# The scale of the softmax's exponential: a register of ScalarE, or a column of SBUF

## The chip, the cores and the metric

The kernel runs on one core of a Trainium2 chip. The metric is device time in microseconds, lower is better. TensorE, VectorE, ScalarE and GpSimd compute, and SyncE starts transfers. Each engine works its own list of instructions in order and waits for the others at semaphores.

## The reference

One transformer layer with modulated layer norms over x of shape (2, 2048, 256): attention with 16 heads of 16 dims and low-rank adapters on all four projections, then a shared SwiGLU and a top-1 routed SwiGLU with 8 experts. Cut to what matters here:

```python
h = _layernorm(x) * (1 + ca) + sa
Q, K, V = (_lora_linear(h, W, b, A, B) for the three projections)      # (2, 2048, 16, 16)
energy = jnp.einsum('nqhd,nkhd->nhqk', Q, K) / jnp.sqrt(jnp.float32(HEAD_DIM))
attn = jax.nn.softmax(energy, axis=-1)
out = jnp.einsum('nhqk,nkhd->nqhd', attn, V)
x = x + ga * _lora_linear(out, Wo, bo, Ao, Bo)
x = x + gb * ffn(_layernorm(x) * (1 + cb) + sb)
```

So there are 2 x 16 = 32 (batch, head) pairs, each with 2048 x 2048 exponentials.

## The kernel before

Stages follow each other: projections, attention over the 32 heads, merge and residual, shared FFN, routing, routed experts. The change lies in attention, which runs from about 130 to 1306 us of the span.

A head is worked in 16 key tiles kt of 128 keys. Queries and keys were brought into the range of half precision by powers of two, found in the run from the size of the weights. `restore` [128, 1], made by VectorE during the projections, holds in every partition the one number that undoes this and divides by 4. The work per key tile is:

- TensorE, `scores` (L1293): twice two products of 512 queries into a pair of PSUM banks; the two pairs of banks take turns, so that score n waits for exponential n - 2 (`s_exp_free`).
- ScalarE, `exps` (L1435): two exponentials of 128x1024, out of a pair of banks into `prob`, which has two buffers by kt.
- TensorE, `weigh` (L1305): the product with the values for the key tile before, out of `prob` into bank 7, eight passes.
- TensorE, `max_half` (L1237): four products of a coming head (12 pairs ahead), from which the softmax's row maxima are found. They go into a ring of 3 banks, each to be emptied before its next use: a product waits for the release of the one three places before.
- VectorE, `reduce_pair` (L1372, L1369): the row maximum of each bank of the ring, 7 in two key tiles. The eighth bank is emptied by ScalarE instead, in `carry` (L1414, Relu into `step_sb`), and folded in by VectorE's next step (L1369).

TensorE's order is written out by hand and repeats every two key tiles. Call the halves of max work A0, A1, B0, B1 and the two scores s0, s1:

- odd kt: A0, weigh, A1, B0, s0, B1, s1
- even kt: A0, A1, weigh, B0, B1, s0, s1

The bank that ScalarE empties is B0 of the odd kt, so A1 of the even kt is the product that waits for it; A0 of the even kt waits for VectorE's reduction of A1 of the odd kt. ScalarE's order over two key tiles is: exponentials a and b, exponentials c and d, then `carry`. Of these c is fed by s0 of an even kt and a by s0 of an odd kt. Once in a head ScalarE has `take_turned` (L1421) too, which waits for a transpose of the negated maxima (L1266, after `negate`, L1377), and once `head_copy` (L1441). Max work ends within the last head but one; the last 41 exponentials run without it.

The exponential's scale is given by a register of ScalarE, filled once at the start of attention from partition 0 of `restore`.

Of the kernel before, what the change touches and what calls it, by code (L numbers as in the profile page):

```python
# [28 lines left out]
U32 = mybir.dt.uint32  # L29
ALU = mybir.AluOpType  # L30
ACT = mybir.ActivationFunctionType
# [152 lines left out]
def block_kernel(nc, io, out):  # L184
    with ExitStack() as ctx:
        def sem(name):
            return ctx.enter_context(nc.semaphore(name))

        ps = ctx.enter_context(nc.psum_tensor("ps", [P, 8, 512], F32))
# [41 lines left out]
        restore = held("restore", [P, 1])  # L231
# [200 lines left out]
        s_exp_free = sem("s_exp_free")  # L432
# [837 lines left out]
        def score_bank(n):  # L1270

            return 2 * (n % 2 if n < THIRD else (n - THIRD) % 3)
# [124 lines left out]
        def carry(act, g):  # L1397


            n, kt = (g - 2) // KT, (g - 2) % KT + 1  # L1400
            first, who = LEAD + 2 * (kt - 1), n + 1
            if first >= PAIRS:
                first, who = first - PAIRS, n + 2
            if g < 2 or who >= NH:
                return
            what = (who, first + 1, 0)
            bank = ps[:, ring.bank(what), :]
            if not steps_of(*what):
                return
            k = earlier(steps_of, who, first + 1)  # L1410
            act.wait_ge(s_max, ring.made(what))
            if k:
                act.wait_ge(s_ring, step_folded[k - 1])
            act.activation(step_sb[:], bank, ACT.Relu).then_inc(s_turned, 1)  # L1414

        def take_turned(act, n):

            what = (n, "turned")
            act.wait_ge(s_max, ring.made(what))
            wait(act, s_mb, n)  # L1420
            act.activation(turned_sb[:], ps[0:KT, ring.bank(what), 0:P], ACT.Copy, scale=1.0 / MAX_UNIT  # L1421
                           ).then_inc(s_turned, 1)

        def attend_scalar(act):
            act.sem_inc(s_hstore, 16)
            act.wait_ge(s_range, 7)
            exponent_scale = nc.alloc_register(act.engine, "exponent_scale")
            act.reg_load(exponent_scale, restore[0:1, 0:1].bitcast(U32))

            def exps(n, kt):  # L1430
                act.wait_ge(s_prob_free, KT * n + kt + 1)
                for half in range(2):
                    bank = score_bank(2 * KT * n + 2 * kt + half)
                    act.wait_ge(s_score, 2 * KT * n + 2 * kt + half + 1)
                    act.activation(prob[:, (kt + 1) % 2, :].rearrange("p (u c n) -> p u c n", u=2, c=2)[:, :, half, :],  # L1435
                                   ps[:, bank:bank + 2, :], ACT.Exp, scale=exponent_scale).then_inc(s_exp_free, 1)

            def head_copy(n):
                act.wait_ge(s_prob_free, AHEAD + KT * (n + 1))
                act.wait_ge(s_hstore, 16 * (n + 1))  # L1440
                act.copy(head_out[:], ps[:, 7, :]).then_inc(s_head, 1)  # L1441

            for n in range(NH):
                for kt in range(KT):
                    carry(act, KT * n + kt)
                    exps(n, kt)
                    if n and kt == 0:
                        head_copy(n - 1)
                    if n + 1 < NH and LEAD + 2 * (kt - 1) == PAIRS + TURN_AT:
                        take_turned(act, n + 1)  # L1450
            head_copy(NH - 1)
# [813 lines left out]
        @block.scalar  # L2265
        def _(act):
            setup_scalar(act)
            project_scalar(act)
            attend_scalar(act)
            merge_scalar(act)  # L2270
            shared_scalar(act)
            routed_scalar(act)
# [74 lines left out]
```

## Time and profile before

| | |
|---|---|
| median of 3 runs | 1747.44 us (1747.0 to 1748.3) |
| profiled execution, its time | 1747.44 us |
| its span | 1744.7 us |
| TensorE busy in the span | 97% |
| VectorE busy | 79% |
| ScalarE busy | 76% |
| mean granted TensorE clock | 0.997 of full speed |

The profiled execution's time is the median itself; 2.7 us of it lie outside the span. Busy shares over the whole span mix stages; the views below are taken in attention. In a row of the timeline the first two numbers are start and length in us, x is how many instructions were merged, and the bracket tells how long the engine was idle before and what released it. Matmuls and back-to-back activations overlap, so the distance between starts is shorter than the length of one.

### The profile page before, as it was taken

The numbers are of one execution on the slowest core, as the hardware profiler recorded it, in microseconds if no ns is written. First come the engines' busy times: TensorE is split into PE (matmuls) and PEld (weight loads), VectorE is DVE, ScalarE is ACT, GpSimd is POOL, SyncE is SP. The second block draws the span as 40 slices with busy tenths as digits, with TensorE's granted clock in tenths as the row PEclk, the third lists the DMA queues.
The fourth block names the chain that finished last, engine by engine and source line by source line (L and its number), as shares of the span: only waits on it lengthen the run. The fifth ranks groups of instructions, "written<-read, shape, count | busy, mean of one in ns | idle before, by whom it ended". The sixth has DMA issues, their size and how long they took to land.

```text
span 1744.7 us, 31097 instructions
## 1 busy us (share of the span) xinstructions
PE 1687.0 (97%) x11097; PEld 652.9 (37%) x11098; DVE 1374.7 (79%) x2723; ACT 1333.0 (76%) x1662; POOL 333.1 (19%) x427
## 2 busy tenths in 40 slices
PE   9999999999999999999999999999989999999997
PEld 5532222222222222222222222222217555799996
DVE  7689999999999999999999999999916422355553
ACT  5449999999999999999999999999997211344442
POOL 5525020040000000000001000001010376133332
PEclk9999999999999999999999999999999999999999
DMA  6322121121110111101322011131025633422221
GB/s 228 101 68 70 34 80 34 70 88 47 43 58 22 31 49 37 34 22 34 88 67 53 22 31 33 45 89 39 26 78 216 263 107 112 129 75 66 67 69 39
DMA packets 76510, 124.94 MB, mean 72 GB/s; under 512 B 15653, under 2 KB 49142, under 8 KB 76253
## 3 DMA queue, kind: packets, MB, share of 16 engines
q1 hardware_dynamic: 67628, 99.33, 18.1%
q0 software_dynamic: 7792, 22.57, 3.9%
q8 instruction: 77, 1.26, 0.3%
q10 hardware_dynamic: 960, 1.34, 0.3%
q14 instruction: 53, 0.43, 0.1%
HBM read 76.50 MB, written 47.21 MB: 71 GB/s over the span
## 4 chain that ended last, share of the span: by engine, by line
PE 83%; DVE 8%; ACT 5%; issue 3%; DMA 0%; POOLq 0%; POOL 0%; ACTq 0%; DVEq 0%
PE ps L1305 27%; PE ps L1237 18%; PE ps L1293 9%; PE ps L2084 8%; DVE mx L1372 7%; PE ps L1620 6%; ACT prob L1435 4%; PE ps L2107 4%; PE ps L1957 3%; PE ps L780 3%; PE ps L1650 2%; PE ps L799 2%; ACT step_sb L1414 1%; PE ps L2063 0%; PE ps L1266 0%
## 5 line engine op out<-in xcount | busy, mean ns | idle before, releaser
L1435 ACT ACTIVATE prob<-ps 128x1024 f32<-128x1024 f32 x1024 | 999.9, 1047 | 76.7 <-PE ps L1293 76.6
L1372 DVE TENSOR_REDUCE mx<-ps 128x1 f32<-128x512 f32 x1558 | 1000.7, 685 | 66.0 <-PE ps L1237 43.7
L1305 PE MATMUL ps<-prob,vs 128*32 128x512 f32 x4096 | 545.5, 605 | 4.3 <-ACT prob L1435 3.5
L1237 PE MATMUL ps<-k_high,q_high 48*128 48x512 f16 x1803 | 494.1, 384 | 22.2 <-DVE mx L1372 0.2
L1293 PE MATMUL ps<-q_high,k_high 50*128 50x512 f16 x2048 | 365.7, 382 | 1.7 <-ACT prob L1435 1.6
L1237 PEld LDWEIGHTS ps<-k_high,q_high 48*128 48x128 f16 x1803 | 125.4, 93 | 592.7 <-DVE mx L1372 408.0
L1369 DVE CUSTOM_DVE_ANT_0 step_sb<-ps,step_sb 128x512 f32<-128x512 f32 x245 | 166.8, 681 | 0.0
L1293 PEld LDWEIGHTS ps<-q_high,k_high 50*128 50x128 f16 x2048 | 98.6, 94 | 173.3 <-ACT prob L1435 166.8
L1464 POOL CAST mb<-turned_sb 16x128 f16<-16x128 f32 x32 | 9.0, 281 | 770.7 <-ACT turned_sb L1421 757.1
L1414 ACT ACTIVATE step_sb<-ps 128x512 f32<-128x512 f32 x245 | 149.9, 612 | 0.2 <-PE ps L1237 0.2
L1305 PEld LDWEIGHTS ps<-prob,vs 128*32 128x32 f32 x4096 | 80.7, 108 | 167.7 <-issue 140.2
L1979 ACT ACTIVATE sgate<-ps 128x512 f32<-128x512 f32 x32 | 19.1, 597 | 117.6 <-PE ps L1620 117.5
L2133 ACT ACTIVATE esig<-ps 128x512 f32<-128x512 f32 x39 | 23.3, 597 | 111.3 <-PE ps L2084 111.3
L2167 DVE TENSOR_TENSOR ehT<-esig,ps 128x512 f32<-128x512 f32 x39 | 26.8, 688 | 98.9 <-PE ps L2084 98.9
L1237 PE MATMUL ps<-k_step,q_high 48*128 48x512 f16 x245 | 94.8, 387 | 0.0
L1823 DVE TENSOR_TENSOR hid<-sgate,ps 128x512 f32<-128x512 f32 x32 | 22.0, 688 | 71.6 <-ACT sgate L1979 71.3
L2084 PEld LDWEIGHTS ps<-xsT,gate_w 128*128 128x128 f32 x624 | 75.7, 192 | 1.9
L2084 PE MATMUL ps<-xsT,up_w 128*128 128x128 f32 x624 | 76.1, 275 | 0.0
L2084 PE MATMUL ps<-xsT,gate_w 128*128 128x128 f32 x624 | 76.0, 275 | 0.0
L2107 PE MATMUL ps<-rdT,ehT 128*128 x312 | 73.7, 380 | 0.0
L2084 PEld LDWEIGHTS ps<-xsT,up_w 128*128 128x128 f32 x624 | 72.8, 192 | 0.0
L2227 POOL DMA_INDIRECT x_in<-x_rows,cix x39 | 37.7, 967 | 152.3 <-DVE eout L2194 110.0
(195 smaller groups left out, 1410.8 us busy)
## 6 DMA issues: line engine op xcount, KB each, us to landing
qk_parts<-parts SPq DMA_DIRECT2D x32, 256.0 KB, 2.4
k_high<-qk_parts SPq DMA_DIRECT2D x63, 128.0 KB, 2.7
head_out<-head_out_sb SPq DMA_DIRECT2D x31, 256.0 KB, 2.6
sorted_in<-zero_row POOLq DMA_DIRECT2D x13, 390.0 KB, 3.7
xs<-sorted_in SPq DMA_DIRECT2D x39, 130.0 KB
xg<-in_x SPq DMA_DIRECT2D x8, 512.0 KB, 5.5
x_rows<-xg SPq DMA_DIRECT2D x8, 512.0 KB, 5.0
n_rows<-n SPq DMA_DIRECT2D x8, 512.0 KB, 3.3
```

The source lines that it names most:

```text
L780: mm = pe.matmul(ps[:, 2 + n % 2, :], wqkv[:, o // 2, k, (o % 2) * P:(o % 2 + 1) * P], hT[g % CPB][:, k, :], start=(k == 0), stop=(k == 1))
L1237: pe.matmul(ps[:, ring.bank((n, m, u)), :], q_high[p][mine, t * P:(t + 1) * P], keys, start=True, stop=True).then_inc(s_max, 1)
L1293: mm = pe.matmul(ps[:, bank + u, :], k_high[p][mine, kt * P:(kt + 1) * P], q_high[p][mine, i * CH:(i + 1) * CH], start=True, stop=True)
L1305: mm = pe.matmul(ps[32 * j:32 * j + 32, 7, :], vs[buf(h)][:, kt, :], prob[:, (kt + 1) % 2, j * CH:(j + 1) * CH], start=(kt == 0), stop=(kt ...
L1369: dve.tensor_tensor_reduce(step_sb[:], bank, step_sb[:], 1.0, LOWEST, ALU.add, ALU.max, largest).then_inc(s_ring, 1)
L1372: dve.tensor_reduce(largest, bank, AX.X, ALU.max).then_inc(s_ring, 1)
L1414: act.activation(step_sb[:], bank, ACT.Relu).then_inc(s_turned, 1)
L1435: act.activation(prob[:, (kt + 1) % 2, :].rearrange("p (u c n) -> p u c n", u=2, c=2)[:, :, half, :], ps[:, bank:bank + 2, :], ACT.Exp, sc ...
L1620: mm = pe.matmul(ps[:, at, :], w[:, k, fc * P:(fc + 1) * P], h2T[:, k, bass.ds(g * CH, CH)], start=(k == 0), stop=(k == 1))
L1957: mm = pe.matmul(ps[:, DOWN_BANK[u] + t // 2, t % 2 * D:(t % 2 + 1) * D], hid[u][:, fc, t * P:(t + 1) * P], wdT[:, fc, :], start=(fc == 0) ...
L2084: mm = pe.matmul(ps[:, bank, fc * P:(fc + 1) * P], w[u][:, c, fc * P:(fc + 1) * P], xsT[u][:, c, :], start=(c == 0), stop=(c == 1))
L2107: mm = pe.matmul(ps[:, 6 + u, 0:D], ehT[u][:, c, :], rdT[:, bass.ds(e, 1), c, :].squeeze(1), start=(c == 0), stop=(c == FC - 1))
```

## The change

The exponential takes its scale from `restore[:, 0:1]`, a column of SBUF with one value for each partition, and no longer from a register. The register and its one load go. The values in the column are all the same, so the arithmetic is the same. Nothing else is changed: order, waits and buffers stay.

```diff
         def attend_scalar(act):
             act.sem_inc(s_hstore, 16)
             act.wait_ge(s_range, 7)
-            exponent_scale = nc.alloc_register(act.engine, "exponent_scale")
-            act.reg_load(exponent_scale, restore[0:1, 0:1].bitcast(U32))
 
             def exps(n, kt):
                 act.wait_ge(s_prob_free, KT * n + kt + 1)
@@
                     act.activation(prob[:, (kt + 1) % 2, :].rearrange("p (u c n) -> p u c n", u=2, c=2)[:, :, half, :],
-                                   ps[:, bank:bank + 2, :], ACT.Exp, scale=exponent_scale).then_inc(s_exp_free, 1)
+                                   ps[:, bank:bank + 2, :], ACT.Exp, scale=restore[:, 0:1]).then_inc(s_exp_free, 1)
```

## Rows read from the trace of the kernel before

**Rows 1.** Engines' busy time in a stretch of attention, by windows.

```profile
core 0: us, PE busy (x) PEld busy (x) DVE busy (x) ACT busy (x) POOL busy (x), PEclk, DMA share, GB/s
500.00:700.00 200.00, 194.10 (x1392) 42.63 (x1388) 189.94 (x351) 187.20 (x228) 8.33 (x20) 1.00 0.14 40
```

**Rows 2.** Waits from 300 to 1200 us: us in total, times, longest.

```profile
PEld ps L1237 <- DVE mx L1372: 307.1, 614, 0.8
...
PEld ps L1293 <- ACT prob L1435: 117.3, 363, 0.4
...
ACT prob L1435 <- PE ps L1293: 61.0, 171, 1.1
```

**Rows 3.** Timeline of two key tiles, all engines, 706 to 711 us.

```profile
706.28 0.66 PE L1293 MATMUL ps<-q_high,k_high 50*128 50x512 f16 x4
...
706.77 1.94 ACT L1435 ACTIVATE prob<-ps 128x1024 f32<-128x1024 f32 x2 [0.28 <-PE ps L1293]
...
708.60 0.60 ACT L1414 ACTIVATE step_sb<-ps 128x512 f32<-128x512 f32 x1
...
709.08 1.96 ACT L1435 ACTIVATE prob<-ps 128x1024 f32<-128x1024 f32 x2
709.25 0.10 PEld L1237 LDWEIGHTS ps<-k_high,q_high 48*128 48x128 f16 x2 [0.39 <-DVE mx L1372]
...
709.57 1.07 PE L1305 MATMUL ps<-prob,vs 128*32 128x512 f32 x8
...
710.80 0.69 PE L1293 MATMUL ps<-q_high,k_high 50*128 50x512 f16 x4
711.09 0.10 PEld L1293 LDWEIGHTS ps<-q_high,k_high 50*128 50x128 f16 x2 [0.41 <-ACT prob L1435]
```

**Rows 4.** Chain that ended last, around 709 and 1255 us: start, us, what.

```profile
708.52 0.69 DVE mx L1372
709.21 0.05 issue
709.25 0.39 PE ps L1237 x2
...
1253.95 0.23 ACT prob L1435
1254.18 0.69 issue
1254.87 1.02 ACT prob L1435
1255.89 0.50 ACT step_sb L1414
1256.43 0.39 PE ps L1237 x2
```

**Rows 5.** ScalarE's instructions by form, whole span: busy us, mean ns, then idle before.

```profile
L1435 ACT ACTIVATE prob<-ps 128x1024 f32<-128x1024 f32 x1024 | 999.9, 1047 | 76.7 <-PE ps L1293 76.6
L1414 ACT ACTIVATE step_sb<-ps 128x512 f32<-128x512 f32 x245 | 149.9, 612 | 0.2 <-PE ps L1237 0.2
L2141 ACT COPY gate_w<-rgT 128x1024 f32 x39 | 40.8, 1046 | 5.4 <-issue 2.3
L877 ACT ACTIVATE parts<-ps,bqk,unit_scale 128x512 f16<-128x512 f32 x32 | 24.7, 771 | 0.0
L2133 ACT ACTIVATE esig<-ps 128x512 f32<-128x512 f32 x39 | 23.3, 597 | 111.3 <-PE ps L2084 111.3
L1755 ACT ACTIVATE std<-mv,eps 128x4 f32<-128x4 f32 x8 | 2.4, 296 | 7.1 <-DVE mv L1729 7.0
L585 ACT ACTIVATE cS_wide<-cT 128x4 f32<-128x4 f32 x1 | 0.2, 190 | 0.0
```

**Rows 6.** ScalarE's timeline where projections end and attention begins.

```profile
128.62 0.78 ACT L875 ACTIVATE qf<-ps,bqk,unit_scale 128x512 f32<-128x512 f32 x1 [1.17 <-PE ps L780]
129.29 0.77 ACT L877 ACTIVATE parts<-ps,bqk,unit_scale 128x512 f16<-128x512 f32 x1
129.96 1.02 ACT L1435 ACTIVATE prob<-ps 128x1024 f32<-128x1024 f32 x1
...
134.78 0.60 ACT L1414 ACTIVATE step_sb<-ps 128x512 f32<-128x512 f32 x1 [0.21 <-PE ps L1237]
135.27 1.93 ACT L1435 ACTIVATE prob<-ps 128x1024 f32<-128x1024 f32 x2
```

**Rows 7.** ScalarE's timeline over the ends of a head.

```profile
715.40 0.25 ACT L1421 ACTIVATE turned_sb<-ps 16x128 f32<-16x128 f32 x1
716.53 1.94 ACT L1435 ACTIVATE prob<-ps 128x1024 f32<-128x1024 f32 x2 [0.88 <-PE ps L1293]
...
722.87 0.60 ACT L1414 ACTIVATE step_sb<-ps 128x512 f32<-128x512 f32 x1
723.35 1.96 ACT L1435 ACTIVATE prob<-ps 128x1024 f32<-128x1024 f32 x2
725.16 0.63 ACT L1441 COPY head_out_sb<-ps 128x512 f32<-128x512 f32 x1
725.62 2.01 ACT L1435 ACTIVATE prob<-ps 128x1024 f32<-128x1024 f32 x2
```

**Rows 8.** ScalarE's timeline at the end of attention.

```profile
1267.52 3.77 ACT L1435 ACTIVATE prob<-ps 128x1024 f32<-128x1024 f32 x4 [0.25 <-PE ps L1293]
...
1271.54 7.58 ACT L1435 ACTIVATE prob<-ps 128x1024 f32<-128x1024 f32 x8
...
1279.45 26.75 ACT L1435 ACTIVATE prob<-ps 128x1024 f32<-128x1024 f32 x29
```

## The prediction

> **What bounds the kernel now.** The page's first part says TensorE, but the change lengthens a ScalarE instruction, so the question is how ScalarE stands in attention. I read the windows first [rows 1]: in 200 us TensorE is busy 194.1, VectorE 189.9 and ScalarE 187.2. All three are near full, so no engine alone is the answer; the waits between them are. They come next [rows 2]: TensorE waits for VectorE's reductions (614 times) and for exponentials (363 times), ScalarE waits for scores (171 times). Each waits for each, which is the sign of a loop through several engines. The timeline of one turn of two key tiles gives the loop [rows 3], and the chain says which part of it decided [rows 4].
>
> **The loop.** s0 of an even key tile starts at 706.28 and feeds exponential c at 706.77. Then ScalarE runs without a gap: c, d, the Relu of `carry` at 708.60, which ends at 709.20. That frees the ring's bank for A1, and TensorE goes on at 709.25 with A0 and A1, weigh at 709.57, B0 and B1, and s0 again at 710.80 [rows 3]. The loop is 710.80 - 706.28 = 4.52 us. The other road to 709.25 goes through VectorE: its reduction of A1's bank runs 708.52 to 709.21 [rows 4]. So the Relu is done 0.01 us before the reduction that the profile names as releaser. The chain names VectorE here, but at 1253.95 to 1256.43 it runs through c, d and the Relu [rows 4]. The two roads are equal within some hundredths.
>
> A second road: exponential b ends at 709.08 + 1.96 = 711.04, and s1 of the even key tile is released by it at 711.09 [rows 3], 0.29 after s0, where the two could follow closer (s0 and s1 take about 0.2 each, estimated from 4 products in 0.69 with 0.38 for the last). From s0 at 706.28 over c, d, Relu, a, b to that s1 is one turn and 0.29 us; it too consists of ScalarE's work end to end.
>
> **What the change does.** It removes one register load, at the start of attention. ScalarE's exponential begins there at 129.96, 0.67 behind the projection's last activation, as that one is behind the one before it (129.29 - 128.62 = 0.67) [rows 6]. The load shows nowhere; I cost its going at 0 (hidden in the activation that runs; without cover some tenths of a microsecond, once).
>
> It adds to each of 1024 exponentials the reading of a column of 128 values. The trace before has no exponential with a column. Nearest rows:
> - Length, 128x512 out of PSUM: 771 ns with bias and scale columns, 597 to 612 without [rows 5]: 159 to 174 for two, 80 to 87 for one.
> - Length, 128x4: 296 with one (`eps`) and 190 without [rows 5]: 106, though for other functions.
> - Distance of starts, 128x512, back to back: 0.67 with two columns [rows 6], 0.48 to 0.49 without (709.08 - 708.60 [rows 3], 135.27 - 134.78 [rows 6]): 0.18 to 0.19 for two, 0.09 to 0.095 for one. So the reading isn't hidden behind the instruction before.
>
> I take 0.09 us for the exponential, in length and in distance alike; bounds are 0.08 and 0.106.
>
> ScalarE: Activation LUTs of the Trainium skill, section "What ACT_TABLE_LOAD costs", puts each column operand at about 93 ns. By the distances the trace agrees within 3 ns, by the lengths of 128x512 one lies 6 to 13 ns below. With 0.093 in place of 0.09 the sum below would come out 1.5 us later.
>
> Does the register cost anything that now goes? The exponential takes 1047 ns; a copy of the same 128x1024 without a register takes 1046 [rows 5]. The distance of two exponentials is (26.75 - 1.04) / 28 = 0.918 [rows 8], that behind a 512-wide Relu 0.48: 0.43 for 512 columns more, so 0.05 fixed in each. I take 0.
>
> **The sum, by place.** Attention with max work has 245 turns (the Relu runs 245 times [rows 5]), 8 to a head, 30.6 heads.
> 1. An ordinary turn, 6 of 8. The loop holds the distances c to d and d to Relu: 2 x 0.09 = 0.18. Of this 0.01 to 0.03 is the Relu's present lead over the reduction; I take 0.02 off: +0.16. The second road holds c, d, a, b's length: 4 x 0.09 = 0.36 in two turns, also 0.18 a turn. Both give the same. What is late next: A1, then weigh, and s0; VectorE too, since it gets its banks late, so its reduction doesn't become the bound. ScalarE's spare time (c starts 706.77, b started about 0.92 after a, so about 1.32 behind b instead of 0.92: 0.40) would hold 4 x 0.09 = 0.36 if only its load counted; the loop doesn't let it, for the spare time lies ahead of c, where ScalarE waits for s0.
> 2. The turn with `head_copy`, 1 of 8. From the Relu at 722.87 over a, b, the copy, c, d to the next Relu ScalarE has no idle time [rows 7]: 4 x 0.09 = +0.36.
> 3. The turn with the transpose, 1 of 8. ScalarE is idle 0.88 before 716.53 [rows 7], since TensorE waits for VectorE's negated maxima. That hides 0.18: 0. Without this cover it would be 0.18.
> Per head 6 x 0.16 + 0.36 + 0 = 1.32; times 30.6: 40.4 us.
> 4. The last 4 + 8 + 29 = 41 exponentials run back to back with no max work [rows 8]: 41 x 0.09 = 3.7 us.
> After attention nothing changes. The sum is 1747.44 + 40.4 + 3.7 = 1791.5 us; the profiled execution's time equals the median of the runs, so no correction is due. By the span it would be 1744.7 + 44.1 = 1788.8.
>
> Bounds: with 0.08 and 0.05 of lead in item 1, (6 x 0.11 + 0.32) x 30.6 + 3.3 = 33.3, so 1781. With 0.106, no lead and nothing hidden in item 3, (7 x 0.212 + 0.424) x 30.6 + 4.3 = 62.7, so 1810.
>
> **Rivals.**
> - *Spare time absorbs it.* If the Relu had a lead of 0.18 or more over the reduction in most turns, and b's end as much slack before s1, ordinary turns would cost nothing: 0.36 x 30.6 + 3.7 = 14.7, so 1762. For it: ScalarE's load of 4.52 - 0.40 + 0.36 = 4.48 still fits the turn, and the chain goes mostly through VectorE. Against it: 709.20 against 709.21 [rows 3, 4].
> - *Only an exposed exponential pays.* If the column were read while the exponential before still runs, only c, which starts an idle ScalarE, would pay: (0.09 - 0.02) x 6 x 30.6 = 12.9, so 1760. The 0.67 of rows 6 speaks against it; for it, that is a pair of two columns and half as long.
> - *Everything is serial.* If the loop took all four exponentials in a turn, 245 x 0.36 + 3.7 = 91.9, so 1839. It needs ScalarE to lose its 0.40 of spare time; nothing in rows 3 asks for that.
> - *Not slower.* The register may cost the exponential something in issue or reading that the comparison with a copy out of SBUF doesn't show. From a register cost of 0.09 on, the change is no loss: 1747. With 0.13 the 0.04 saved would be lost in ordinary turns to the reduction, which is as late, and count in items 2 and 4: 0.16 x 30.6 + 1.6 = 6.5, so 1741. The 1047 against 1046 speaks against both.
>
> **How the numbers follow.** Forecast case 0.66 (1781 to 1810), the two that land near 1761 together 0.17, serial 0.06, no change 0.06, faster 0.03, between serial and forecast the rest. Predicted: 1791.5. Left out of the range are serial, no change and faster, 0.15 together; so the range goes from 1758, just under the two near 1761, to 1810. A difference under 0.2% (3.5 us) isn't told from no change in this kernel. Slower 0.91, within 0.2% 0.06, faster 0.03.
>
> **What would show it.** Exponentials of 1.13 to 1.14 us in the mean and back-to-back ones 1.01 apart; ScalarE busy 92 us more in total; a turn of 4.68 to 4.70 in place of 4.52, with the same order and the wait of A1 put down to the Relu; the copy's turn 0.36 longer; the last 29 exponentials in about 29.4 us in place of 26.75; merge and FFN as long as before, only later. I'd be wrong in the price if exponentials are not 0.09 longer, and in the loop if they are and the turn grows by under 0.1 or over 0.25.

## The result and the profile after

The changed kernel takes 1797.36 us (median of 4 runs, 1796.91 to 1797.86), the kernel before 1747.22 on the same chip. The ratio is 1.0287, with a 95% interval of 1.027 to 1.0305: 50.1 us slower, where 44.1 was forecast. The profiled execution was a long one of its kind, 1800.91 us with a span of 1799.1, so of times in it only attention is compared. In what follows a turn is the distance from one Relu of `carry` to the next.

First the busy time in the stretch of [rows 1], in the same order of columns (TensorE, its weight loads, VectorE, ScalarE, GpSimd, clock, DMA):

```profile
500.00:700.00 200.00, 189.96 (x1331) 41.10 (x1327) 182.16 (x338) 193.99 (x219) 7.20 (x18) 1.00 0.12 36
```

TensorE and VectorE do less in 200 us than before (1331 products in place of 1392), ScalarE is busy for 6.8 us more. The granted clock is 1.00 as before: the clock has no part in it. By form, for [rows 5]:

```profile
L1433 ACT ACTIVATE prob<-ps,restore 128x1024 f32<-128x1024 f32 x1024 | 1088.1, 1131 | 39.0 <-PE ps L1293 24.2
L1414 ACT ACTIVATE step_sb<-ps 128x512 f32<-128x512 f32 x245 | 147.8, 603 | 0.0
```

The exponential has a new operand in its name, `restore`, and takes 1131 ns in place of 1047: +84 ns. Its idle time went from 76.7 to 39.0 us. So 88 us of work was added, 38 of it filled idle time, and the rest, 50, is the new time. The waits from 300 to 1200 us, for [rows 2]:

```profile
PEld ps L1237 <- DVE mx L1372: 247.6, 406, 0.8
...
PEld ps L1293 <- ACT prob L1433: 165.4, 350, 0.7
...
DVE mx L1372 <- PE ps L1237: 77.1, 232, 0.6
...
ACT prob L1433 <- PE ps L1293: 17.2, 28, 0.9
...
PEld ps L1237 <- ACT step_sb L1414: 4.4, 24, 0.2
```

TensorE's waits for exponentials grew from 117.3 to 165.4 us, ScalarE's named waits for scores fell from 61.0 to 17.2. VectorE, which waited 29 us for TensorE's products before, waits 77. One turn on ScalarE, for [rows 3]:

```profile
718.57 4.35 ACT L1433 ACTIVATE prob<-ps,restore 128x1024 f32<-128x1024 f32 x4
722.81 0.60 ACT L1414 ACTIVATE step_sb<-ps 128x512 f32<-128x512 f32 x1
723.29 4.32 ACT L1433 ACTIVATE prob<-ps,restore 128x1024 f32<-128x1024 f32 x4
727.50 0.60 ACT L1414 ACTIVATE step_sb<-ps 128x512 f32<-128x512 f32 x1
...
732.22 0.60 ACT L1414 ACTIVATE step_sb<-ps 128x512 f32<-128x512 f32 x1
...
736.90 0.60 ACT L1414 ACTIVATE step_sb<-ps 128x512 f32<-128x512 f32 x1
```

The turn is (736.90 - 722.81) / 3 = 4.70 in place of 4.53. Over all 184 ordinary turns of each trace the mean is 4.714 in place of 4.539: +0.175. Four merged exponentials look like solid work, but 1.13 and three distances of 1.00 are 4.13, not 4.32: about 0.2 us between b and c is still spare. ScalarE is not the bound by its load. The chain in the same place shows the part of the prediction's second road that runs over ScalarE:

```profile
720.52 1.29 DVE mx L1372 x2
...
721.82 1.11 ACT prob L1433
722.92 0.03 ACT step_sb L1414
722.95 0.34 issue
723.29 2.14 ACT prob L1433 x2
725.43 0.05 issue
725.47 0.39 PE ps L1293 x2
```

It goes from d over the Relu, a and b to s1, which TensorE starts 0.05 us after the end of b. Ahead of d it names VectorE's reduction and not c, as that reduction ended just when d began; but no exponential waits for VectorE in the kernel's code (`exps` waits for `s_prob_free` and `s_score`, both raised by TensorE). So the chain doesn't show s0 and c.

The ends of a head, for [rows 7]:

```profile
708.41 0.60 ACT L1414 ACTIVATE step_sb<-ps 128x512 f32<-128x512 f32 x1
...
710.88 0.61 ACT L1439 COPY head_out_sb<-ps 128x512 f32<-128x512 f32 x1
...
713.35 0.65 ACT L1414 ACTIVATE step_sb<-ps 128x512 f32<-128x512 f32 x1
...
740.30 2.12 ACT L1433 ACTIVATE prob<-ps,restore 128x1024 f32<-128x1024 f32 x2 [0.68 <-PE ps L1293]
742.31 0.60 ACT L1414 ACTIVATE step_sb<-ps 128x512 f32<-128x512 f32 x1
```

The Relus around the same places in the kernel before:

```profile
713.12 0.60 ACT L1414 ACTIVATE step_sb<-ps 128x512 f32<-128x512 f32 x1
...
718.35 0.60 ACT L1414 ACTIVATE step_sb<-ps 128x512 f32<-128x512 f32 x1
...
727.44 0.68 ACT L1414 ACTIVATE step_sb<-ps 128x512 f32<-128x512 f32 x1
```

The copy's turn takes 713.35 - 708.41 = 4.94 in place of 727.44 - 722.87 = 4.57 (+0.37). The transpose's turn takes 742.31 - 736.90 = 5.41 in place of 718.35 - 713.12 = 5.23 (+0.18), though 0.68 us of idle time is left in it. The means of the 30 turns of either kind are 4.940 in place of 4.575 and 5.426 in place of 5.252. Last the end of attention, for [rows 8]. The last row there stops at the edge of the window that was asked for: the kernel before has 30 exponentials in this place too, and not 29, and its last two are this line:

```profile
1304.99 2.12 ACT L1435 ACTIVATE prob<-ps 128x1024 f32<-128x1024 f32 x2
```

The changed kernel's 30 are this one:

```profile
1327.29 30.32 ACT L1433 ACTIVATE prob<-ps,restore 128x1024 f32<-128x1024 f32 x30
```

(30.32 - 1.13) / 29 = 1.007 from start to start, in place of 0.918: +0.089. The last exponential ends at 1357.61, before at 1307.11: 50.5 us later, which is the whole of the change. Attention began 1.5 us earlier in this trace (128.44 in place of 129.96), so by itself it grew by 52.0 us.

### The profile page after: what moved, and what is told of

Read it like the earlier page. It is cut to its first block, busy times and chain, and to the rows that moved or that the text cites. A ratio compares the mean times of both kernels' runs of the same rounds, so it can differ in the third digit from the quotient of the medians.

```text
span 1799.1 us, 31096 instructions
## 1 busy us (share of the span) xinstructions
PE 1715.8 (95%) x11097; PEld 651.0 (36%) x11098; DVE 1374.8 (76%) x2723; ACT 1423.3 (79%) x1662; POOL 332.5 (18%) x427
## 4 chain that ended last, share of the span: by engine, by line
PE 51%; ACT 26%; DVE 14%; issue 8%; DMA 0%; POOLq 0%; DVEq 0%; POOL 0%; ACTq 0%
ACT prob L1433 24%; DVE mx L1372 12%; PE ps L1305 12%; PE ps L2082 8%; PE ps L1237 8%; PE ps L1618 6%; PE ps L1955 3%; PE ps L780 3%; PE ps L1293 3%; PE ps L2105 3%; PE ps L1648 2%; PE ps L799 1%; ACT step_sb L1414 1%; PE ps L1266 0%; PE ps L622 0%
## 5 line engine op out<-in xcount | busy, mean ns | idle before, releaser
L1433 ACT ACTIVATE prob<-ps,restore 128x1024 f32<-128x1024 f32 x1024 | 1088.1, 1131 | 39.0 <-PE ps L1293 24.2
L1305 PE MATMUL ps<-prob,vs 128*32 128x512 f32 x4096 | 545.5, 605 | 7.1 <-ACT prob L1433 6.0
L1237 PE MATMUL ps<-k_high,q_high 48*128 48x512 f16 x1803 | 504.3, 384 | 20.8 <-DVE mx L1372 0.2
L1293 PE MATMUL ps<-q_high,k_high 50*128 50x512 f16 x2048 | 387.1, 382 | 25.6 <-ACT prob L1433 2.3
L1237 PEld LDWEIGHTS ps<-k_high,q_high 48*128 48x128 f16 x1803 | 127.0, 93 | 569.8 <-DVE mx L1372 347.1
L1293 PEld LDWEIGHTS ps<-q_high,k_high 50*128 50x128 f16 x2048 | 98.3, 94 | 243.0 <-ACT prob L1433 236.4
L1305 PEld LDWEIGHTS ps<-prob,vs 128*32 128x32 f32 x4096 | 80.6, 108 | 172.0 <-issue 152.9
L1237 PE MATMUL ps<-k_step,q_high 48*128 48x512 f16 x245 | 94.7, 386 | 0.0
L2225 POOL DMA_INDIRECT x_in<-x_rows,cix x39 | 37.7, 967 | 156.8 <-DVE eout L2192 114.1
```

The lines of the kernel that those rows point to most:

```text
L1237: pe.matmul(ps[:, ring.bank((n, m, u)), :], q_high[p][mine, t * P:(t + 1) * P], keys, start=True, stop=True).then_inc(s_max, 1)
L1293: mm = pe.matmul(ps[:, bank + u, :], k_high[p][mine, kt * P:(kt + 1) * P], q_high[p][mine, i * CH:(i + 1) * CH], start=True, stop=True)
L1305: mm = pe.matmul(ps[32 * j:32 * j + 32, 7, :], vs[buf(h)][:, kt, :], prob[:, (kt + 1) % 2, j * CH:(j + 1) * CH], start=(kt == 0), stop=(kt ...
```

## The experiments

Twelve kernels, each beside the kernel before on the same chip (its medians were 1745.57 for the first four, 1745.05 for the next four and 1746.03 for the last four). As this median differs by up to 2 us from chip to chip, runs of different groups are compared by what they take over the kernel before beside them. The first four ask what is paid and where.

**A constant as scale.**

```diff
-            exponent_scale = nc.alloc_register(act.engine, "exponent_scale")
-            act.reg_load(exponent_scale, restore[0:1, 0:1].bitcast(U32))
...
-  ps[:, bank:bank + 2, :], ACT.Exp, scale=exponent_scale)
+  ps[:, bank:bank + 2, :], ACT.Exp, scale=2.0 ** -10)
```

Expected: 

> The exponential's scale is the constant 2^-10 written into the instruction, the register and its load are gone; the rest is the kernel before. Theory (a register costs nothing, the column alone is paid): 1747, exponentials of 1047 ns. Rival (a register costs something too, and the column is dearer by that much than it looks): each 0.01 us of register cost takes at least 0.4 us off in the tail and up to 5 us off in all, so 1740 or less if it costs 0.015 us or more, and exponentials under 1040 ns.

Measured 1746.38, ratio 1.0005 [0.9995, 1.0014]. The form's row:

```profile
L1433 ACT ACTIVATE prob<-ps 128x1024 f32<-128x1024 f32 x1024 | 1000.7, 1049 | 77.6 <-PE ps L1293 77.3
```

1049 ns with a constant, 1047 with the register. The register cost nothing that shows, and taking it out gains nothing; the whole price is the column's.

**A column as bias, the scale still from the register.**

```diff
-  ps[:, bank:bank + 2, :], ACT.Exp, scale=exponent_scale)
+  ps[:, bank:bank + 2, :], ACT.Exp, bias=eps[:, 0:1], scale=exponent_scale)
```

Expected: 

> Kernel before, scale still from the register, but the bias comes from the column eps (1e-5, which drops out of the softmax's quotient). Theory (any column operand costs 0.084 to 0.09 us an exponential, and only their number counts): as the changed kernel, 1797, within 3. Rival (the scale column, or giving up the register, is what costs): 1747, or a value clearly apart from 1797.

Measured 1796.86, ratio 1.0292 [1.0275, 1.0309]; the exponential again takes 1131 ns. It doesn't matter which operand is a column.

**The column in half of the key tiles.**

```diff
             def exps(n, kt):
+                scale = restore[:, 0:1] if kt % 2 else exponent_scale
```

Expected: 

> Column as scale in key tiles of odd kt only (exponentials c and d), register in the others: 512 of 1024 exponentials. Theory (two roads: s0 over c, d and the Relu to A1, once a turn; s0 over c, d, Relu, a, b to s1, over two turns): c and d lie on the first road whole, so an ordinary turn grows by 0.15 to 0.17, nearly as with all four: 1782 to 1788. Rival (ScalarE's load is what counts): half of the whole growth at most, 1772 or less.

Measured 1783.27, ratio 1.0213 [1.0196, 1.023]. Then the other half, `kt % 2 == 0`:

Expected: 

> Column as scale in key tiles of even kt only (exponentials a and b). Theory of two roads: a and b lie on the second alone, 0.18 in two turns, so 0.07 to 0.09 a turn, plus 0.18 in the turn of the head's copy and 1.8 in the tail: 1765 to 1773. If only the first road exists: an ordinary turn grows by nothing, 1750 to 1755. Rival (load): the same time as with odd kt.

Measured 1776.13, ratio 1.0174 [1.0157, 1.0191]. ScalarE's timeline, first of the kernel with odd tiles:

```profile
716.10 0.60 ACT L1414 ACTIVATE step_sb<-ps 128x512 f32<-128x512 f32 x1
...
720.80 0.60 ACT L1414 ACTIVATE step_sb<-ps 128x512 f32<-128x512 f32 x1
```

and of the one with even tiles:

```profile
717.72 0.60 ACT L1414 ACTIVATE step_sb<-ps 128x512 f32<-128x512 f32 x1
...
722.37 0.60 ACT L1414 ACTIVATE step_sb<-ps 128x512 f32<-128x512 f32 x1
```

Turns of 4.70 and of 4.65. The means over all ordinary turns are 4.704 and 4.660. Half the columns cost 37.7 us, the other half 30.6 alone, and all of them 50: the parts add up to more than the whole. If only ScalarE's load counted, the two halves together could cost at most what all of them cost, as each half would fill spare time first. Roads that lie side by side can give more, as only the longest counts. That c and d alone make nearly the full turn fits the first road, which holds them both; the second, with c and d in it once in two turns, would give half of that. The even tiles missed their expectation (1765 to 1773): +0.12 a turn where the second road gives 0.09. There had to be a road I hadn't seen, with a and b in it; the last experiments look for it.

**Two columns.**

```diff
-  ps[:, bank:bank + 2, :], ACT.Exp, scale=restore[:, 0:1])
+  ps[:, bank:bank + 2, :], ACT.Exp, bias=eps[:, 0:1], scale=restore[:, 0:1])
```

Expected: 

> The changed kernel, with the bias from the column eps too: two columns an exponential. Theory: each column costs the same, so about 1.215 us an exponential, a turn of 4.52 + 4 x 0.088 = 4.87, per head 7 x 0.34 + 0.70 = 3.1, and 41 x 0.176 in the tail: 1847 to 1853, twice the growth of one column. Rival (the second column is read along with the first): 1797. Rival (load alone, with 0.40 spare in a turn): the first column would have used up the spare time and the second add its whole 4 x 0.088 a turn, 1797 + 90.

Measured 1851.33, ratio 1.061 [1.0592, 1.0628].

```profile
L1433 ACT ACTIVATE prob<-ps,eps,restore 128x1024 f32<-128x1024 f32 x1024 | 1163.3, 1215 | 16.7 <-PE ps L1293 15.8 <-issue 0.9
```

1047, 1131, 1215 ns with none, one and two columns: 84 each. The time grows by 50 and by 106 us, nearly in proportion. So the second column isn't hidden in the first, and the first hadn't used up spare time that the second then lacked.

**The column ahead of the transpose's idle time.** With `kt in (11, 12)` in place of `kt % 2`:

Expected: 

> Column in key tiles 11 and 12 of each head only, the four exponentials ahead of the idle time of the transpose's turn (0.88 us before the next exponential). Theory: that idle time hides all four, 1747 to 1749. Rival (all turns alike): 0.175 x 30.6 = 5.4, 1753.

Measured 1746.14, ratio 1.0004 [0.9994, 1.0013]. With `kt in (9, 10)`:

Expected: 

> Column in key tiles 9 and 10 of each head only, the four exponentials before those: the last of them releases the s1 behind which the weigh, the last maxima of the head, negate and the transpose wait. Theory (second road, no cover before the transpose): up to 4 x 0.088 = 0.35 a head, 1753 to 1758. Rival (the transpose's idle time covers these too, as my sum took it): 1747 to 1749.

Measured 1755.93, ratio 1.0062 [1.0045, 1.0079], 10.9 us over before, or 0.35 us for each of 31 heads. Its turns around the four exponentials:

```profile
707.69 0.60 ACT L1414 ACTIVATE step_sb<-ps 128x512 f32<-128x512 f32 x1
...
712.41 0.60 ACT L1414 ACTIVATE step_sb<-ps 128x512 f32<-128x512 f32 x1
...
717.06 0.60 ACT L1414 ACTIVATE step_sb<-ps 128x512 f32<-128x512 f32 x1
...
722.33 0.60 ACT L1414 ACTIVATE step_sb<-ps 128x512 f32<-128x512 f32 x1
```

4.72, 4.65 and 5.27, in place of two of about 4.53 and 5.23: 0.19 + 0.12 + 0.04 = 0.35. The idle time covers the exponentials of tiles 11 and 12 and not those of 9 and 10. These are paid in full, all four. The reason is read from the changed kernel's chain: the s1 that waits for the last of them (734.88) stands ahead of the weigh (735.48), the last maxima (VectorE, 736.84), `negate` (738.04) and the transpose (738.39).

**s0 earlier.** In the even key tiles of TensorE's order, the changed kernel otherwise kept:

```diff
                         weigh(h, kt - 1)
+                        if ahead:
+                            scores(pe, *following, 0)
                         if beside:
                             max_half(pe, who, first + 1, 0)
                             max_half(pe, who, first + 1, 1)
                         if ahead:
-                            scores(pe, *following, 0)
                             scores(pe, *following, 1)
```

Expected: 

> The changed kernel with s0 ahead of B0 and B1 in even key tiles, in TensorE's written order. c can then start 0.21 us earlier against weigh. Theory (both roads run through s0 to c): an ordinary turn shrinks by up to 0.17 as far as VectorE, which has 0.31 to 0.34 idle in a turn and gets B0 and B1 later by 0.21, lets it: 1770 to 1790. Rival (ScalarE's load bounds, it has nothing to gain from an earlier score): 1797.

Measured 1783.61, ratio 1.0219 [1.0202, 1.0236]: 38.6 us over the kernel before, where the changed kernel is 50.1 over it, so 11.6 us come back. Two Relus of it:

```profile
712.29 0.60 ACT L1415 ACTIVATE step_sb<-ps 128x512 f32<-128x512 f32 x1
...
716.94 0.60 ACT L1415 ACTIVATE step_sb<-ps 128x512 f32<-128x512 f32 x1
```

The turn is 4.65 (4.661 in the mean), as with the columns in even tiles only. Two kernels stopping at the same 4.65 point at one road, which has a and b in it and s0 not. Reading the trace again along ScalarE's Relu gives it: s1 is released by the end of b; A0, weigh, A1 and B0 of the odd key tile follow; the Relu takes B0 and so can't start before it; then a, b, and the next s1. This is the third road; the last round tests it.

**The same order on the kernel before.**

Expected: 

> The kernel before, register and all, with s0 ahead of B0 and B1 in even key tiles. Question: what held the changed kernel with that order at a turn of 4.65? Theory of a third road (s1 over A0, weigh, B0 of the odd key tile, Relu, a, b's end to the next s1; one turn, a and b in it): without columns it is 4.48, so this kernel isn't held at 4.65 by it; VectorE, which gets B0 and B1 later, may cost something: a turn of 4.50 to 4.60, 1743 to 1763. Rival (TensorE's order and VectorE alone give 4.65 with s0 early): 1770 or more.

Measured 1737.70, ratio 0.9953 [0.9939, 0.9966]. ScalarE's timeline:

```profile
726.52 0.60 ACT L1415 ACTIVATE step_sb<-ps 128x512 f32<-128x512 f32 x1
...
731.00 0.60 ACT L1415 ACTIVATE step_sb<-ps 128x512 f32<-128x512 f32 x1
...
735.49 0.60 ACT L1415 ACTIVATE step_sb<-ps 128x512 f32<-128x512 f32 x1
```

Turns of 4.48 and 4.49; the mean over all ordinary ones is 4.503. The time missed its expectation (1743 to 1763) by 5 us: VectorE's later banks cost nothing that shows, and this kernel beats both others. The rival (4.65 with s0 early, whatever the columns) is out. But the 4.48 that the third road was given is no measurement: it is 4.65 less the price of two columns, and these turns don't show that this road decides them. The chain has no ScalarE instruction in it from 720 to 734; a part of it:

```profile
723.09 0.99 PE ps L1305 x8
724.08 0.32 PE ps L1293 x2
724.40 0.22 PE ps L1237 x2
724.62 0.30 PE ps L1293 x2
724.92 0.21 PE ps L1237
725.14 0.99 PE ps L1305 x8
```

It is TensorE's products end to end, and TensorE is busy for 197.7 of the 200 us from 500 to 700, where it was 194.1. So here TensorE's own work makes the turn of 4.50, as far as a chain with modelled ends of products can tell. The third road without columns is at most as long.

**The same order, column in odd key tiles, then in even ones.**

Expected: 

> s0 early, column in odd key tiles only (c and d). Theory: the first two roads have 0.2 us more room with s0 early and the third holds neither c nor d, so a turn close to that of s0 early without columns, within 0.05, while without s0 early these columns cost 0.17 a turn: within 3 to 15 us of e9. Rival (the columns of c and d cost the same wherever s0 stands): 38 above e9, as in the pair before.

Measured 1746.77, ratio 1.0005 [0.9995, 1.0014], 9.1 us over the one before. The same columns cost 37.7 us where s0 stood late. The mean ordinary turn is 4.514 in place of 4.503, so with s0 early c and d cost 0.01 a turn, where they had cost 0.165.

Expected: 

> s0 early, column in even key tiles only (a and b). Theory of the third road: s0 isn't in it, so moving s0 gives nothing back; the turn stays 4.65, 1774 to 1779, as with the written order of before. Rival (the growth of a and b came over the road through s0): it falls as with all four, 1765 or less.

Measured 1772.35, ratio 1.015 [1.0134, 1.0165]: 34.7 us over the kernel with s0 early and no column. It is 2 us under the expected range, but the turn, 4.660 in the mean, is what the third road says. A turn of it on TensorE and ScalarE, where L1293 is s1, L1305 the weigh, L1237 with `k_step` at 715.31 is B0, and L1415 is the Relu:

```profile
713.77 0.10 PEld L1293 LDWEIGHTS ps<-q_high,k_high 50*128 50x128 f16 x2 [0.52 <-ACT prob L1437]
...
714.31 1.06 PE L1305 MATMUL ps<-prob,vs 128*32 128x512 f32 x8
...
715.31 0.39 PE L1237 MATMUL ps<-k_step,q_high 48*128 48x512 f16 x1
...
715.76 0.60 ACT L1415 ACTIVATE step_sb<-ps 128x512 f32<-128x512 f32 x1 [0.18 <-PE ps L1237]
716.26 2.11 ACT L1437 ACTIVATE prob<-ps,restore 128x1024 f32<-128x1024 f32 x2
...
718.42 0.10 PEld L1293 LDWEIGHTS ps<-q_high,k_high 50*128 50x128 f16 x2 [0.52 <-ACT prob L1437]
```

From s1 to s1, 718.42 - 713.77 = 4.65, with every step named: the Relu has been idle for 0.18 until B0 is there, and b ends at 716.26 + 2.11 = 718.37. In the kernel with s0 early and no column a and b take 1.94 together in place of 2.11. That is 0.17 of the road, and the mean turn grew by 0.157: the road passes the 4.50 of TensorE's own work and then decides.

**The column at the end only,** `KT * n + kt >= KT * (NH - 2) + 12`.

Expected: 

> Kernel before with the column in the last 40 exponentials only, which run back to back with no max work. Theory: each pays its 0.088: +3.5 over before. Rival (back to back the column is read ahead): +0.

Measured 1749.03, ratio 1.0017 [1.0008, 1.0026], +3.0 us (1.4 to 4.5 by the interval). The last 30 exponentials take 30.32 us in its trace, as in the changed kernel, so back-to-back exponentials pay in full.

## Why the prediction was right, and where not

- *The loop, not the load.* Right, and shown by the halves (more than the whole), by two columns (in proportion) and by moving s0, which takes 11.6 us back while ScalarE's instructions stay the same.
- *Price of a column.* 0.09 forecast, 0.084 in length and 0.089 in distance measured. ScalarE: Activation LUTs of the Trainium skill ("What ACT_TABLE_LOAD costs") puts a column operand at about 93 ns; the distance agrees within 4 ns, the length is 9 ns shorter. (With 0.093 the prediction's sum would come out 1.6 us later, not 1.5.)
- *Register.* Forecast at nothing; a constant in its place takes the same time within 0.14%. The load's going shows nowhere either: the first exponential starts 0.66 us behind the activation before it (127.78 and 128.44), where it was 0.67. What the load would take without cover no run shows.
- *Item 1, ordinary turn.* +0.16 forecast, +0.175 measured, 2.8 us over the 184 turns. The 0.02 taken off for the Relu's lead were not to be had; that this is because the second road had no such lead is argued, not shown.
- *Item 2, copy's turn.* +0.36 forecast, +0.37 measured.
- *Item 3, transpose's turn.* This is the term that failed: 0 forecast, +0.17 measured, 5.2 us over the 30 turns and the largest part of what was missed. I took the idle time to hide what the turn adds. It hides only the four exponentials right ahead of it (tiles 11 and 12). The four before them (tiles 9 and 10) lie on the way to the transpose and count with 0.35 once, where I had counted them with 0.16.
- *Item 4, the end.* +3.7 forecast, +3.0 measured by itself. There are 42 exponentials and not 41, for the reason given with [rows 8]; that is 0.09 us.
- *All items.* The measured turns add up to 184 x 0.175 + 30 x 0.365 + 30 x 0.174 = 48.4, and from the last Relu to the last exponential it is 45.91 in place of 42.28: 52.0 us in all, the growth of attention. The 44.1 forecast is 7.9 short of it, 2.8 by item 1 and 5.2 by item 3. The medians differ by 50.1, 6.0 more than forecast.
- *What the profile would show.* The Relu as releaser of A1 hardly came (24 times from 300 to 1200 us). The reduction is late too, as its product comes from a TensorE that waited for b, and the two still end together (723.41 and 723.40 in the turn above). This sign was wrong, though the turn grew as forecast.
- *Third road.* Not in the prediction. With a and b longer it is 4.65, under the 4.70 of the others, so it cost the sum nothing. That it cost nothing is luck: the prediction had not looked for it, and had it been more than 0.05 longer it would have been in the time. It decides when a and b are longer and c and d aren't, or when s0 is early; without columns it is estimated at 4.48.

The rival "spare time absorbs it" falls with the turn of 4.70 while 0.2 us are spare; "only an exposed exponential pays" falls with the end of attention, 1.007 apart; "everything is serial" and "not slower" fall with the times.

Open: the first two roads were not told apart in the changed kernel (both run through s0 and both give 4.68 to 4.71), and the third road's length without columns was not measured. In the profiled execution the part after attention is 3.9 us longer than before, though nothing was changed there; the spans of the other four are 3.2 to 4.2 us shorter than this one's, but where they save it no trace shows.

## What to carry to other kernels

Where three engines are all over 90% busy, follow one turn from a release back to itself, and list every such road with its length; a dearer instruction costs what it adds to the longest road, and the next shorter road (here 0.05 us below) decides what a repair can win. Idle time on an engine need not hide what stands before it in that engine's order: ask for each instruction who waits for it ahead of the idle time. An operand that all partitions share belongs in the instruction or a register. If a loop through s0 decides, move s0 earlier: that alone made the kernel before 0.47% faster, until TensorE's own work decided.

## What the runs showed of the hardware

A 128x1024 exponential out of PSUM takes 1047 to 1049 ns with a scale from a register or a constant, 1131 with one column operand and 1215 with two, scale or bias alike (one column: 1131 either way). Back-to-back starts lie 0.918 us apart without and 1.007 with a column. The register's value is taken at no cost that these runs could show.
